# Delta attention with its output products at the end, value triangles four chunks at a time, and identity products in TensorE's pauses

**Profiler page.** One profiled execution on the slowest core, in us unless ns is written; L12 is line 12 of the kernel. 1 busy time (PEld: TensorE's weight loads), 2 busy tenths in 40 slices (PEclk: granted clock), 3 DMA queues, 4 the chain that ended last, 5 costly groups with the idle time before them and its releaser, 6 DMA issues.

```text
span 670.4 us, 10545 instructions
## 1 busy us (share of the span) xinstructions
PE 569.6 (85%) x4008; PEld 450.6 (67%) x4008; DVE 378.9 (57%) x721; ACT 251.5 (38%) x468; POOL 171.0 (26%) x147
## 2 busy tenths in 40 slices
PE   6999875479899599999999969998888759899996
PEld 5656541356698478888888853667635548798886
DVE  3353337869743654544455556232568663888894
ACT  2232326635401245554454422222143403455552
POOL 1000000566520124444444400000110021454442
PEclk9899978569956679999999978999889956999998
DMA  9867804000100112222222104974000001666750
GB/s 353 365 269 328 357 0 127 2 1 1 49 2 2 48 32 75 82 83 89 94 94 94 63 1 194 401 324 194 1 0 1 1 0 59 209 208 220 245 188 32
DMA packets 16129, 81.95 MB, mean 122 GB/s; under 512 B 5976, under 2 KB 5984, under 8 KB 11488
## 3 DMA queue, kind: packets, MB, share of 16 engines
q1 hardware_dynamic: 16096, 81.49, 32.8%
HBM read 79.88 MB, written 1.61 MB: 122 GB/s over the span
## 4 chain that ended last, share of the span: by engine, by line
PE 51%; issue 19%; DVE 16%; POOL 8%; ACT 4%; DMA 1%; DVEq 0%; POOLq 0%; SPq 0%; ACTq 0%
PE ps L1487 7%; PE ps L1519 5%; PE ps L1605 5%; PE ps L1692 4%; DVE PG L1345 4%; PE ps L1897 3%; POOL WG_L L558 3%; POOL WD_L L562 3%; PE ps L1434 3%; PE ps L1636 3%; PE ps L1885 3%; PE ps L1863 2%; PE ps L1743 2%; PE ps L1508 2%; PE ps L1774 1%
## 5 line engine op out<-in xcount | busy, mean ns | idle before, releaser
L606 POOL TENSOR_TENSOR WE_L<-CTX_T,WE_H 128x2048 fp32r<-128x2048 f32 x11 | 50.9, 4624 | 120.0 <-ACT WE_H L865 120.0
L558 POOL TENSOR_TENSOR WG_L<-big,WG_H 128x1024 fp32r<-128x1024 f32 x17 | 40.8, 2399 | 88.1 <-ACT WG_H L793 88.1
L1171 DVE TENSOR_TENSOR big<-ps,big 128x512 f32<-128x512 f32 x34 | 22.2, 687 | 68.1 <-ACT big L806 68.1
L1692 PE MATMUL ps<-XT_H,WG_H 128*128 128x512 f32 x136 | 54.6, 402 | 4.0 <-POOL WG_L L558 3.0
L1605 PE MATMUL ps<-big,ident 128*128 128x128 f32 x240 | 44.7, 340 | 10.7 <-POOL big L543 10.7
L1692 PE MATMUL ps<-XT_L,WG_H 128*128 128x512 f32 x136 | 53.6, 394 | 0.0
L1692 PE MATMUL ps<-XT_H,WG_L 128*128 128x512 f32 x136 | 53.5, 393 | 0.0
L1519 PE MATMUL ps<-CTX_N,big 128*64 128x256 f32 (+1 forms) x416 | 46.7, 380 | 6.0 <-issue 5.2
L1605 PEld LDWEIGHTS ps<-big,ident 128*128 128x128 f32 x240 | 37.6, 234 | 19.0 <-POOL big L543 18.0
L1487 PE MATMUL ps<-CTX_T,big 128*64 128x512 f32 (+1 forms) x256 | 48.0, 526 | 0.0
L1519 PEld LDWEIGHTS ps<-CTX_N,big 128*64 128x64 f32 (+1 forms) x416 | 35.0, 137 | 15.5 <-issue 7.3
(11 more groups left out here) (296 smaller groups left out, 1284.7 us busy)
## 6 DMA issues: line engine op xcount, KB each, us to landing
CTX_T<-in_w_ffn SPq DMA_DIRECT2D x22, 1024.0 KB, 5.1
CTX_N<-in_ctx_n SPq DMA_DIRECT2D x5, 3328.0 KB, 12.5
CTX_T<-in_ctx_t SPq DMA_DIRECT2D x5, 3202.0 KB, 13.3
big<-in_w_ffn SPq DMA_DIRECT2D x17, 512.0 KB, 4.0
big<-in_w_ffn SPq DMA_DIRECT2D x17, 256.0 KB, 2.6
CTX_N<-in_ctx_n SPq DMA_DIRECT2D x1, 2048.0 KB, 10.2
W<-in_w_small SPq DMA_DIRECT2D x1, 2048.0 KB
CTX_N<-in_ctx_n SPq DMA_DIRECT2D x1, 1280.0 KB, 12.6
```

Source lines behind the costliest of these rows:

```text
L558: pool.tensor_tensor(WG_L[r], WG[r], WG_H[r].bitcast(F32), ALU.subtract).then_inc(wg_low, 1)
L606: pool.tensor_tensor(WE2_L[r], WE2[r], WE2_H[r].bitcast(F32), ALU.subtract).then_inc(we_low, 1)
L1171: dve.tensor_tensor(G[:, m], ps[:, 2 * m + 1], G[:, m], ALU.mult).then_inc(h0_done, 1)
L1692: last = pe.matmul(dst, w, x, start=(k == 0), stop=(k == len(terms) - 1))
```

**Starting point.**

| what | value |
|---|---|
| time, median of 3 runs | 670.6 us (667.07 to 672.09) |
| the profiled execution's own time | 672.13 us |
| its span | 670.4 us |
| TensorE matmul busy | 569.6 us (85%) |
| VectorE busy | 378.9 us (57%) |
| ScalarE busy | 251.5 us (38%) |
| GpSimd busy | 171.0 us (26%) |
| mean granted clock of TensorE | 0.89 |
| chain that ended last, by engine | TensorE 51%, issue 19%, VectorE 16%, GpSimd 8%, ScalarE 4% |

**Reference program.**

```python
def step(S, inp):
    q_t, k_t, v_t, b_t = inp
    v_new = (v_t - jnp.einsum('bhd,bhdm->bhm', k_t, S)) * b_t[..., None]
    S = S + jnp.einsum('bhd,bhm->bhdm', k_t, v_new)
    o_t = jnp.einsum('bhd,bhdm->bhm', q_t, S)
    return (S, o_t)
...
o = o * jax.lax.rsqrt(jnp.mean(o * o, axis=-1, keepdims=True) + EPS) * o_norm_w
out = o.transpose(0, 2, 1, 3).reshape(b, l, HIDDEN) @ Wo.T
```

**Change tried.** The outputs of the delta attention are no longer made in two parts. All of them come after the scan, with 64 keys in one product instead of 32, and the waits that belonged to the first part are gone. The value triangles are solved for 4 chunks and both halves at once, four times, each time ahead of the outer products of chunks 0 to 3, instead of for all 16 chunks and one half, twice. ScalarE squares the outputs from PSUM; VectorE no longer copies them out and squares them, and reads PSUM again when it scales. TensorE makes products of the identity with itself, which nobody reads, at eleven places: 10 ahead of each of the five later layer norms' transposes, 18, 8, 7 and 9 in the delta attention, 18 and 14 in the last stage.

```diff
-                def solve_values(r):
-                    m = slice(HM * r, HM * (r + 1))
+                def solve_values(begin, end):
+                    c = slice(begin, end)
                     first = 0
                     for t in range(CHUNK - 1):
...
-                for r in range(2):
-                    solve_values(r)
-                    outer_of(0, r)
-                for c in range(1, CHUNKS - 1):
+                for c in range(CHUNKS - 1):
+                    if c < CHUNKS // SOLVED:
+                        solve_values(SOLVED * c, SOLVED * (c + 1))
                     for r in range(2):
                         outer_of(c, r)
...
-                act.wait_ge(o_half, 1)
                 for k in range(2):
                     act.wait_ge(ut_ready, k + 3)
                     turned_u(slice(0, P), k)
+                for k in range(2):
+                    act.wait_ge(o_ready, k + 1)
+                    act.activation(OSQ[:, 2 * k:2 * k + 2].rearrange("p i c -> p (i c)"), ps[:, 2 + k],
+                                   ACT.Square).then_inc(o_sq, 1)
...
-                    dve.wait_ge(o_ready, k + 1)
-                    raw_o = ps[:, 2 + k].rearrange("p (h m) -> p h m", m=HD)
-                    chain(dve.tensor_copy(by_head(ON1, k), raw_o))
-                    chain(dve.tensor_tensor(by_head(OSQ, k), by_head(ON1, k), by_head(ON1, k), ALU.mult))
+                    dve.wait_ge(o_sq, k + 1)
                     chain(dve.reduce_sum(flat(os, k), by_head(OSQ, k), axis=AX.X))
...
-                    dve.tensor_tensor(by_head(ON1, k), by_head(ON1, k), bcast(flat(os, k), [P, 2 * H, HD]),
+                    raw_o = ps[:, 2 + k].rearrange("p (h m) -> p h m", m=HD)
+                    dve.tensor_tensor(by_head(ON1, k), raw_o, bcast(flat(os, k), [P, 2 * H, HD]),
...
+            def keep_warm(products, bank=7):
+
+                for _ in range(products):
+                    pe.matmul(ps[:, bank, 0:P], ident[:], ident[:], start=True, stop=True)
+
             def norm(k, wait=True):
 
+                if k:
+                    keep_warm(10)
...
-                def outputs(part, i, first, end):
-
-                    pe.wait_ge(ut_taken, 4 + 2 * part)
-                    pe.wait_ge(kq_taken, 4 * i + 4)
-                    for h in range(first, end):
+                def outputs(i):
+
+                    for h in range(H):
                         for half in range(2):
...
-                            last = pe.matmul(ps[q, 2 + i // 2, col:col + HD], AT[i][keys, h, S // 2 * part:],
...
+                            last = pe.matmul(ps[q, 2 + i // 2, col:col + HD], AT[i][q, h], UT[q, i, HD * h:HD * (h + 1)],
...
                 for m in range(DC):
                     keys_queries(0, m)
+                keep_warm(18, 3)
                 for c in range(CHUNKS - 1):
...
-                        if c > 10:
-                            outputs(0, c - 11, HC * r, HC * (r + 1))
+                keep_warm(8, 3)
                 turn_u(1, 0, HD)
-                for i in range(NT):
-                    outputs(1, i, 0, H)
+                keep_warm(7, 3)
+                pe.wait_ge(ut_taken, 6)
+                for i in range(NT):
+                    outputs(i)
+                keep_warm(9)
...
                 gates(N_ROUTE, E1)
+                keep_warm(18)
                 pe.wait_ge(route_done, 1)
...
+                keep_warm(14)
                 pe.wait_ge(xn_low, 1)
                 gather(0)
```

More of the change, by code:

```diff
@@ L42 @@
 MASKS_A_CHUNK = 3
+SOLVED = 4
 KQ_MADE = [None, 1, 3, 4, 5, 7, 8, 9]
@@ L314, in perceiver @@
             sem(n) for n in ("causal_made", "qm_ready", "kq_ready", "kq_taken"))
-        un_ready, ut_ready, ut_taken, o_half, o_ready, os_v, os_a, on1_ready, ot_ready, ot_taken = (
-            sem(n) for n in ("un_ready", "ut_ready", "ut_taken", "o_half", "o_ready", "os_v", "os_a", "on1_ready", "ot_ready",
+        un_ready, ut_ready, ut_taken, o_sq, o_ready, os_v, os_a, on1_ready, ot_ready, ot_taken = (
+            sem(n) for n in ("un_ready", "ut_ready", "ut_taken", "o_sq", "o_ready", "os_v", "os_a", "on1_ready", "ot_ready",
                              "ot_taken"))
@@ L523, in _ @@
                 pool.wait_ge(links_kept, 1)
-                def solve_values(r):
-                    m = slice(HM * r, HM * (r + 1))
+                def solve_values(begin, end):
+                    c = slice(begin, end)
                     first = 0
                     for t in range(CHUNK - 1):
[L529 to L534, removed]
+                        later = CHUNK - 1 - t
+                        part = tmp_v[:, 0:(end - begin) * later * HD].rearrange("p (c t m) -> p c t m", t=later, m=HD)
+                        chain(pool.tensor_tensor(part, bcast_last(links_s[:, c, first:first + later], HD),
+                                                 VB4[:, c, t:t + 1].to_broadcast([P, end - begin, later, HD]), ALU.mult))
+                        chain(pool.tensor_tensor(VB4[:, c, t + 1:], VB4[:, c, t + 1:], part, ALU.add))
+                        first += later
                     pool.sem_inc(vt_done, 1)
@@ L744, in fill_values @@
                 def fill_values(c, r):
-                    act.wait_ge(vt_done, r + 1)
+                    act.wait_ge(vt_done, c // SOLVED + 1)
                     if c > 1:
@@ L1624, in turn_u @@
                             last.then_inc(ut_ready, 1)
-                def outputs(part, i, first, end):
-                    pe.wait_ge(ut_taken, 4 + 2 * part)
-                    pe.wait_ge(kq_taken, 4 * i + 4)
-                    for h in range(first, end):
+                def outputs(i):
+                    for h in range(H):
                         for half in range(2):
-                            at = S * half + S // 2 * part
-                            q = slice(at, S * (half + 1))
+                            q = slice(S * half, S * (half + 1))
                             col = D * (i % 2) + HD * h
-                            keys = slice(at, at + S // 2)
-                            last = pe.matmul(ps[q, 2 + i // 2, col:col + HD], AT[i][keys, h, S // 2 * part:],
[L1637 to L1640, removed]
+                            last = pe.matmul(ps[q, 2 + i // 2, col:col + HD], AT[i][q, h], UT[q, i, HD * h:HD * (h + 1)],
+                                             start=True, stop=True)
+                    if i % 2:
                         last.then_inc(o_ready, 1)
-                    if not part and i == NT - 1 and end == H:
-                        last.then_inc(o_half, 1)
                 for m in range(DC):
                     keys_queries(0, m)
+                keep_warm(18, 3)
                 for c in range(CHUNKS - 1):
```

**Predicted.** The prediction took the scan's chain through GpSimd, TensorE and VectorE as the bound where the change acts, with TensorE's low clock breaking it late. Terms -16 + 1 - 4 - 10 + 2 = -27 us gave 643 us, range 631 to 655.

**Effect.** The kernel now needs 4.0% less time.

The changed kernel takes 642.11 us (median of 4 runs, 640.37 to 645.37), the kernel before, measured beside it, 669.54 us. The ratio is 0.9596 with a 95% interval of 0.9541 to 0.9651: 27.4 us less. The mean granted clock of TensorE rose from 0.89 to 0.95. TensorE's matmul busy time hardly changed, 569.6 us before and 566.3 us after, and so did its count of instructions, 4008 and 4000: 128 output products went and 124 identity products came, each of two instructions.

A forecast was written before the change was run, and what follows sets the result against it.

The forecast's parts named there:

- The late scan: Delta attention's scan from chunk 11: with output products moved to the end, half-steps return to 1.69 us, about 16 us saved.
- The early scan: Scan before chunk 11: first outer products start earlier, but three solves stand between later ones; with identity products ahead, +1 us.
- Behind the scan: After the last sum: squares on ScalarE shorten VectorE's tail and the projection gets a better clock, about -4 us.
- The stage starts: Pauses at stage starts: identity products fill them and restore the clock, 2.7 and 5.0 us plus 2 elsewhere, -10 us.
- identity products that outlast their pause: At the filled pauses: identity products running past the pause delay the next work, +2 us.
- The way to the other side: Clock falls anyway, 124 products cost 63 us, three fifths outside pauses: about 689 us; chance of over 1% slower 0.02.

**Why the prediction came out right, and where its sum did not.**

The cause, first. Most of the gain comes through TensorE's granted clock. With the first part of the output products put back between the scan's sums the kernel took 655.28 us instead of 642.11, 13.2 us more, and the end of the scan ran at 0.50 again instead of 1.00; without the identity products it took 661.05 us, 18.9 us more. The two add up to more than the whole gain of 27.4 us, because behind the scan the moved products cost more where identity products are missing. From the last sum to the fourth norm the kernel before took 190.00 us; with the output products moved and no identity products it was 196.10, and with both changes 188.71. Without the identity products the transposes of the solved values, the output products and the projection in that stretch took 1.4, 1.4 and 2.5 us longer.

*The late scan (chunks 11 to 14), forecast at -16 us, was -13.8 us.* The mechanism, sums that no longer share TensorE's queue with output products at the low clock, was right. The term that was mis-sized is the count: from the sum at 177.61 the prediction counted seven more to the last one, and there are eight, at 1.74 us instead of 1.69. The trace after has its last sum 13.9 us behind the matching one, where it had been 27.7.

What the products cost there is mostly the clock, by an estimate from an added run. The kernel before ran chunks 11 to 14 at 0.50, the lower of the two levels (1.2 of 2.4 GHz), although TensorE was busy for all of the 21 us. With the products back in the scan and two identity products added behind each group, the clock was 1.00 and the late scan took 20.45 us instead of 27.48, though it had more to do. Taking those two products' 0.55 us (half of a sum's 1.10) out of each of seven half-steps, I estimate 16.6 us for the scan with its output products at the high clock, against 12.26 without them. So of the 15.2 us that they cost in the scan, some 11 are the clock, and the rest is the wait of 2.2 us for the transposed values and room on the queue. That split is an estimate, since without added work the clock never stayed high there. Why the clock is granted low between these small products, and high with full-size ones added, is not shown. The Trainium skill, page "TensorE: Matmul & The Clock Gate", Part 1, says that the low clock is the default and that activity releases it. This trace agrees for the pauses: the first products of the last stage stood behind one (TensorE was busy for 3.2 of the 10 us ahead of them) and ran at 0.50 before, and at 1.00 once identity products filled it. But the engine's busy share in the profile does not tell which level is granted: TensorE was busy all the time at a granted clock of 0.50 in the kernel before, and all the time at 1.00 with the identity products added in the scan.

*The early scan (from ScalarE's table load ahead of the scan to chunk 11), forecast at +1 us, was +2.2 us.* The 18 identity products ahead of the scan took 6.7 us at a mostly low clock, and the first sum stood behind them until 131.46, while GpSimd's first outer products had begun at 127.15.

```profile
124.90 6.73 PE L1424 MATMUL ps<-ident 128*128 128x128 f32 x36
127.15 2.35 POOL L544 TENSOR_TENSOR big<-big 128x256 f32<-128x256 f32 x4 [0.18 <-POOL big L534]
131.46 1.95 PE L1613 MATMUL ps<-big,ident 128*128 128x128 f32 x16
```

From the table load to chunk 11 is 55.78 us after. Without identity products it was 53.70 us, about the 53.55 of before; with the triangles as before it was 53.52 us even with them. So the loss needs both: smaller triangles that are ready early, and identity products that are not done. The smaller triangles alone bring nothing that can be measured: with the triangles as before, the kernel took 642.16 us.

*Behind the scan, forecast at -4 us, it was -1.3 us from the last sum to the fourth norm.* The step that failed is a term that was not there. The prediction let the final output products cost what they had cost. Their number stayed (128 products, 256 instructions), but each now has 64 stationary columns instead of 32 (the stationary operand is the one that is loaded into the engine first), and the run took 10.44 us where it had taken 5.76. At the low clock 60 instructions of them took 3.00 us, 50 ns each, against 112 in 2.97 us, 27 ns each, before. At the high clock it is 26 ns (76 in 2.00 us). The Trainium skill, same page, "LDWEIGHTS (loading the stationary operand)", gives the time of one load as its columns over 1.2 in nanoseconds, from which I estimate 53 and 27 ns for 64 and 32 columns. The trace, which has the load and the product of an instruction together, agrees at the low clock and has half at the high one, where the trace decides. The rest gave back 6.0 us: 1.4 ahead of the output products, 1.1 between them and the projection, 1.4 in the projection (3.72 us instead of 5.17) and 2.0 in the routed stage behind it. What the squares on ScalarE are worth in this is not shown, since no run changes them alone.

*The stage starts, forecast at -10 us with +2 us for identity products that outlast their pause, were -16.2 us net.* The mechanism was right and the size too small. Only two windows were worked out, 2.7 and 5.0 us, and 2 us allowed for all the rest; the traces have 3.1 us at the second norm, 3.1 at the fourth, 3.5 at the fifth and 6.6 in the last stage. By the kernel without identity products, these give 2.9, 2.0, 1.6 and 6.6 us of that, 13.1 in all; the other 3.1 us, nearly all at the fourth and fifth norms, came without them, in code that did not change, and their cause is open (between kernels with the same code there, the fourth norm's stretch differs by nearly 2 us). Outlasting cost little: in the last stage 18 products took 6.15 us at a mostly low clock and ended about 1 us late, and the work behind them then ran at 1.00 instead of 0.50.

The terms' errors, +2.2, +1.2, +2.7 and -8.2 us, and a drift of about -0.5 us ahead of the change, make -2.6; the sum of -27 and the difference of -29.5 us between the two traces agree to that. The total of 643 us was right by mechanisms that held and, in part by luck, by sizes that cancelled. The way to the other side, a clock that falls all the same while the identity products stand outside the pauses, did not come: with 124 of them no stretch is slower by more than 0.1 us than without, but for the early scan.

**What to carry to other kernels.**

Look at the granted clock of each stretch before reading TensorE's busy share as a limit: a stretch that is busy all the time at 0.50 may be cured by moving the small products out of it, or, as here (chunks 11 to 14 went from 27.48 to 20.45 us), even by adding full-size ones. Products of the identity in a pause are paid back where the next work is long and stands on the path (6.6 us for 32 of them in the last stage), and cost where the next work is ready before they end (2.1 us ahead of the scan). When small products are regrouped, count the stationary columns as well as the instructions.

**What the runs showed of the hardware that was not expected.**

TensorE went through more instructions by being given more: 165 in 16 us at a granted clock of 0.50, and 256 in 16 us at 1.00 once four full-size products stood behind each group of small ones.

Eight further groups of four full-size identity products in the late scan cost nothing in the whole (641.91 us against 642.11): TensorE then ran 1.79 us per half-step without a break, the pace that the other engines set.

The output products behind the scan kept their number, 256 instructions, but not their time: with twice the stationary columns an instruction took 50 ns instead of 27 at the low clock, and 26 ns at the high one, where 32 columns took 15.5 ns (129 in 2.00 us in the kernel with the products in two parts and with identity products).
